# Reading a projection from PSUM with ScalarE instead of VectorE, and taking the first 16 steps of row maxima during it, in a three-layer transformer kernel

**Trace summary.** The page is one execution under the profiler, slowest core; times in us unless marked ns, Lnnn a source line. Parts: engine busy times, 40 slices in busy tenths (PEclk is TensorE's granted clock), DMA queues, the critical chain, the costliest instruction groups (busy, mean ns, idle before and its releaser), DMA issues.

```text
span 849.4 us, 11733 instructions
## 1 busy us (share of the span) xinstructions
PE 790.0 (93%) x4033; PEld 326.0 (38%) x4033; DVE 691.4 (81%) x1201; ACT 429.5 (51%) x588; POOL 441.5 (52%) x648
## 2 busy tenths in 40 slices
PE   3999999988999979999999999998999899999997
PEld 1554555543334534444433211111123344444443
DVE  5888655858999768898957699999998789878875
ACT  4795647366334224443202488786773544444442
POOL 0388878986663106856673966953902221223211
PEclk9999999999999989999999999999999999999999
DMA  9845544343210050000180102313533000000001
GB/s 364 248 136 155 167 131 120 102 123 71 62 43 1 1 222 1 0 1 1 30 115 5 32 21 56 65 34 41 57 27 30 1 1 0 1 26 25 0 1 50
DMA packets 49337, 54.54 MB, mean 64 GB/s; under 512 B 11660, under 2 KB 40316, under 8 KB 49276
## 3 DMA queue, kind: packets, MB, share of 16 engines
q1 hardware_dynamic: 41980, 47.86, 20.9%
q0 software_dynamic: 7296, 5.91, 4.4%
HBM read 41.02 MB, written 2.10 MB: 51 GB/s over the span
## 4 chain that ended last, share of the span: by engine, by line
PE 58%; DVE 27%; ACT 6%; issue 4%; POOL 4%; DMA 0%; DVEq 0%; ACTq 0%
PE ps L1559 16%; DVE work L1324 13%; PE ps L1423 11%; PE ps L1425 11%; PE ps L1424 11%; ACT work L667 3%; PE ps L1721 2%; PE ps L1694 2%; DVE wa L1164 2%; DVE wa L1175 2%; DVE wa L910 1%; PE ps L1432 1%; POOL work L542 1%; POOL wa L563 1%; PE ps L1506 1%
## 5 line engine op out<-in xcount | busy, mean ns | idle before, releaser
L1559 PE MATMUL ps<-work,wf 128*128 128x512 f16 x896 | 233.2, 384 | 10.8 <-ACT wa L748 3.9
L542 POOL TENSOR_TENSOR work<-work 128x512 f16<-128x512 f32 x56 | 64.9, 1160 | 223.5 <-ACT work L757 223.5
L1324 DVE TENSOR_REDUCE work<-ps 128x1 f16<-128x512 f32 x256 | 159.4, 683 | 9.6 <-PE ps L1694 9.3
L810 ACT ACTIVATE wa<-ps 128x1024 f32<-128x1024 f32 x128 | 126.6, 1025 | 49.5 <-PE ps L1707 49.4
L1164 DVE SCALAR_TENSOR_TENSOR wa<-ps,work,wa 128x512 f32<-128x512 f32 x168 | 125.2, 745 | 23.4 <-PE ps L1559 16.5
L1175 DVE SCALAR_TENSOR_TENSOR wa<-ps,work,wa 128x512 f32<-128x512 f32 x168 | 125.4, 746 | 14.6 <-PE ps L1559 7.7
L1559 PEld LDWEIGHTS ps<-work,wf 128*128 128x128 f16 x896 | 85.6, 99 | 126.1 <-ACT wa L748 8.9
L748 ACT ACTIVATE wa<-ps,work 128x512 f32<-128x512 f32 x112 | 76.1, 680 | 100.0 <-PE ps L1559 100.0
L1423 PE MATMUL ps<-wa,work 128*128 128x512 f16 (+1 forms) x328 | 121.0, 369 | 4.8 <-DVE wa L910 3.6
L1424 PE MATMUL ps<-wa,work 128*128 128x512 f16 (+1 forms) x328 | 120.8, 368 | 0.0
L1425 PE MATMUL ps<-wa,work 128*128 128x512 f16 (+1 forms) x328 | 120.7, 368 | 0.0
(11 more groups left out here) (151 smaller groups left out, 1182.3 us busy)
## 6 DMA issues: line engine op xcount, KB each, us to landing
work<-in_gate_z SPq DMA_DIRECT2D x28, 128.0 KB, 2.9
work<-in_gate_w SPq DMA_DIRECT2D x28, 128.0 KB, 3.0
work<-in_up_z SPq DMA_DIRECT2D x28, 128.0 KB, 2.8
work<-in_up_w SPq DMA_DIRECT2D x28, 128.0 KB, 2.9
work<-in_down_z SPq DMA_DIRECT2D x28, 128.0 KB, 3.0
work<-in_down_w SPq DMA_DIRECT2D x28, 128.0 KB, 2.2
work<-in_down_s SPq DMA_DIRECT2D x28, 128.0 KB, 3.0
work<-in_qkvw SPq DMA_DIRECT2D x1, 3072.0 KB, 10.4
```

The lines of the kernel that those rows point to most:

```text
L542: pool.tensor_tensor(h_t[b][1], h_f[b], h_t[b][0], ALU.subtract).then_inc(hf_lo, 1)
L810: act.activation(probs[kb % PB][:, t % 2, :, :], ps[:, 3 + t % 2 * 2:5 + t % 2 * 2, :], ACT.Exp, scale=HD ** -0.5).then_inc(exp_done, 1)
L1324: dve.tensor_reduce(maxima[:, p % 2, at:at + 1], ps[:, r % 3, :], AX, ALU.max).then_inc(max_done, 1)
L1559: mm = pe.matmul(ps[:, bank, :], w[:, g, ib * P:(ib + 1) * P], x_in[part][:, g, :], start=part == 0, stop=part == 1)
```

**Timings so far.**

- median of 3 runs: 852.93 us (851.91 to 853.64)
- the profiled execution's own time: 851.32 us
- its span: 849.4 us
- TensorE busy: 790.0 us (93%)
- VectorE busy: 691.4 us (81%)
- ScalarE busy: 429.5 us (51%)
- GpSimd busy: 441.5 us (52%)
- chain that ended last, by engine: PE 58%, DVE 27%, ACT 6%, issue 4%, POOL 4%

**Task.**

```python
def _L0_attn_b_ref(x, attn_qkvw, attn_qkvb, attn_ow, attn_ob):
    HEADS = 32
    B, S, H = x.shape
    hd = H // HEADS
    scale = 1.0 / np.sqrt(hd)
    qkv = x @ attn_qkvw + attn_qkvb
    qkv = qkv.reshape(B, S, 3, HEADS, hd)
    q = jnp.transpose(qkv[:, :, 0], (0, 2, 1, 3))
    k = jnp.transpose(qkv[:, :, 1], (0, 2, 1, 3))
    v = jnp.transpose(qkv[:, :, 2], (0, 2, 1, 3))
    scores = jnp.einsum('bhqd,bhkd->bhqk', q, k) * scale
    probs = jax.nn.softmax(scores, axis=-1)
    ctx = jnp.einsum('bhqk,bhkd->bhqd', probs, v)
    ctx = jnp.transpose(ctx, (0, 2, 1, 3)).reshape(B, S, H)
    return ctx @ attn_ow + attn_ob
```

**Change tried.** AHEAD goes from 12 to 16. During each of the eight query and key units of batch 1 two whole steps of scores and maxima run (four reductions) instead of three halves of steps on average. The read of these eight units from PSUM, with scale and bias, goes from VectorE to ScalarE (`Identity` with a bias), just ahead of the copy that makes the high part. The reciprocals of batch 0's sums stay at the same steps e = 80 to 83 of the exponentials (before t = 92 to 95, now t = 96 to 99). The output projections of batch 0 stay at t = 128, 132 and 136, so they fall on e = 112, 116 and 120 instead of 116, 120 and 124.

```diff
-    AHEAD = 12
+    AHEAD = 16
...
-        EARLY = ((0,), (1, 2), (3,), (4, 5), (6,), (7, 8), (9,), (10, 11))
-
         def early(n, half):
-            parts = [(t, j) for t in EARLY[n] for j in range(2)]
-            at = len(parts) // 2
-            return parts[at:] if half else parts[:at]
+            return [(2 * n + half, j) for j in range(2)]
+
+        def unit_bank(b, n):
+            return 4 + n % 4 if b == 0 else 7 if n >= 8 else 3 + n % 4
...
+            act.wait_ge(bias_loaded, 16)
             for n in range(8):
+                i = QK_ORDER[n]
+                act.wait_ge(qkv_mm, UNITS + n + 1)
+                if n >= 2:
+                    act.wait_ge(qk_lo[1], n - 1)
+                else:
+                    act.wait_ge(qk_lo[0], 7 + n)
+                act.activation(qk_full[n % 2], ps[:, unit_bank(1, n), :], ACT.Identity, scale=1.0 / WS,
+                               bias=bias_qk[:, i:i + 1]).then_inc(qkv_out, 1)
                 qk_high(1, n)
...
-                    elif b:
-                        dve.wait_ge(qk_lo[0], 7 + n)
...
             for n in range(8):
-                for t, j in early(n, 0):
-                    maxes(t, (j,))
-                qkv_evict(1, n)
-                for t, j in early(n, 1):
-                    maxes(t, (j,))
+                for half in range(2):
+                    for t, j in early(n, half):
+                        maxes(t, (j,))
             for t in range(AHEAD, STEPS):
                 maxes(t)
                 if t < AHEAD + CH:
                     qkv_evict(1, 8 + t - AHEAD)
-                if 92 <= t < 92 + CH:
+                if 80 <= t - AHEAD < 80 + CH:
                     for i in range(2):
                         dve.wait_ge(ctx_moved[i], moved(SP_PAIRS - 2 + i))
-                    part = head_sum[:, (t - 92) * P:(t - 91) * P]
+                    part = head_sum[:, (t - AHEAD - 80) * P:(t - AHEAD - 79) * P]
                     dve.reciprocal(part, part).then_inc(inv_ready, 1)
```

More of the change, by code:

```diff
@@ L1290, in _ @@
             dve.wait_ge(bias_loaded, 16)
-            def unit_bank(b, n):
-                return 4 + n % 4 if b == 0 else 7 if n >= 8 else 3 + n % 4
             def qkv_evict(b, n):
@@ L1668, in qkv_unit @@
                     pe.wait_ge(qkv_out, u)
-                bank = ps[:, 4 + n % 4 if b == 0 else 7 if n >= 8 else 3 + n % 4, :]
+                bank = ps[:, unit_bank(b, n), :]
                 for hb in range(HB):
```

**Effect.** The edit hardly moved the run time (-0.23%).

The kernel after takes 850.35 us (median of 20 runs, 847.82 to 852.75) against 852.45 us (median of 20, 851.32 to 853.64). The ratio is 0.9977, 95% interval 0.9969 to 0.9985: 2.1 us, or 0.23%, faster. The profiled execution of the kernel after took 850.46 us (span 848.6) and that of the kernel before 851.32 us (span 849.4), so the two traces hold 0.8 us of the difference.

What follows compares the result with a forecast made beforehand. TensorE was taken to bound the projection and the steps behind the last maxima, VectorE the loop between. Sum: 852.93 - 0.7 - 1.1 = 851.1 us, range 849.2 to 852.9.

Steps and rivals of the forecast that it cites:

- the loop keeps its pace: Loop of steps behind the projection: VectorE sets the pace, 10.30 us for eight steps, with no term for a change.
- The term at the end of the projection: End of batch 1's query and key projection: VectorE's read no longer precedes the last reductions, about 0.7 us saved.
- The term behind the last maxima: Exponentials behind the last maxima: last group without output projection saves 2.1 us, group gaining one loses 1.0, net 1.1 saved.
- The projection's pace: Query and key projection of batch 1: TensorE sets the pace, visits every 1.72 us, units stay at 3.44 us.
- The rival, a longer dip of TensorE's clock: Around the reciprocals, 588 to 592 us: longer or second dip of two to three microseconds gives 854.8 us; slower 0.11.

**Why the prediction of 851.1 us was near and where its sum was wrong.**

The prediction said that TensorE paces the projection of queries and keys, that the change saves 0.7 us at its end and 1.1 us behind the last row maxima, and had no term for the loop of steps between them: 1.8 us in all. Measured were 2.1 us (ratio 0.9977, 0.9969 to 0.9985). That the total lies so close is luck: the traces give 0.18 and 0.60 us for the two terms, 1.0 us less than forecast, and 1.0 us for a piece that was not in the sum. The forecast time of 851.1 us also started from 852.93 us, the median of three runs, and over 20 runs the kernel before takes 852.45 us; this is 0.5 of the 0.75 us by which 851.1 lies above the measured 850.35 us.

**The main cause is the lead, not the read.** With the lead of 16 steps and the read left to VectorE the kernel took 851.0 us, ratio 0.9982 (0.9971 to 0.9994); with the read by ScalarE and the lead of 12 it took 851.45 us, ratio 0.9995 (0.9986 to 1.0004). These intervals overlap, and the traces decide. From the start of the projection of batch 1 to the last weighing, less the stretch around the reciprocals, they give 187.96 us before, 186.49 with the lead alone (1.47 gained), 187.62 with the read alone (0.34 gained) and 186.18 with both (1.78 gained). And of what the lead brings, the larger part is a side effect, shown by a kernel that had everything of the change but the transpose of the maxima at its old place among the exponentials. It took 852.01 us, ratio 0.9995 (0.9985 to 1.0006), with 10.30 us for eight steps instead of 10.20, and 187.28 us for the same stretch, so 1.10 of the 1.78 us were gone.

**The step that failed: the loop keeps its pace.** The prediction read 10.30 us for eight steps from the trace before and had no term for a change of it. But a lead that goes from 12 to 16, with groups of eight steps, moves the transpose (one per group, 0.21 us) by half a group against the weighings. Ten groups became 0.10 us shorter, 1.0 us in all, about as much as either term of the sum was forecast to give. In the kernel before, one group on the chain of waits is:

```profile
511.57 0.03 DVE work L1329
511.61 0.10 issue
511.71 0.66 DVE work L1324
512.37 0.05 issue
512.41 0.39 PE ps L1694
512.80 0.22 PE ps L1707 x2
513.02 0.99 PE ps L1721 x8
514.01 0.37 PE ps L1694 x2
514.38 6.76 DVE work L1324 x11
521.14 0.00 issue
521.14 0.70 DVE work L1324
```

Transpose (L1329), one reduction (L1324), then scores held by it (L1694), the weighing behind them (L1721, 1.0 us), the scores behind that, and twelve reductions. In the kernel after (the reduction is L1327, the transpose L1332):

```profile
514.15 1.77 DVE work L1327 x3
...
515.94 0.69 DVE work L1327
...
516.65 0.04 DVE work L1332
...
516.79 4.24 DVE work L1327 x7
521.02 0.00 issue
521.03 1.30 DVE work L1327 x2
```

Both have thirteen reductions on the chain. The thirteen take 0.66 + 6.76 + 0.70 = 8.12 us before and 1.77 + 0.69 + 4.24 + 1.30 = 8.00 us after. What makes the difference is a short wait for scores that has gone. It is too short to be printed as idle time, and shows in the starts of single reductions. In the kernel before, the scores behind a weighing, and the reductions around them:

```profile
507.93 0.39 PE L1694 MATMUL ps<-work 48*128 48x512 f16 x1
...
507.67 0.68 DVE L1324 TENSOR_REDUCE work<-ps 128x1 f16<-128x512 f32 x1
508.35 0.69 DVE L1324 TENSOR_REDUCE work<-ps 128x1 f16<-128x512 f32 x1
508.96 0.68 DVE L1324 TENSOR_REDUCE work<-ps 128x1 f16<-128x512 f32 x1
```

The same in the kernel after:

```profile
507.79 0.39 PE L1695 MATMUL ps<-work 48*128 48x512 f16 x1
...
507.75 0.68 DVE L1327 TENSOR_REDUCE work<-ps 128x1 f16<-128x512 f32 x1
508.35 0.68 DVE L1327 TENSOR_REDUCE work<-ps 128x1 f16<-128x512 f32 x1
508.95 0.68 DVE L1327 TENSOR_REDUCE work<-ps 128x1 f16<-128x512 f32 x1
```

A reduction that nothing holds starts 0.60 us after the one ahead. In the kernel before, the one at 508.35 starts 0.68 us after it, 0.03 us behind the end of its scores (507.93 + 0.39 = 508.32), and the next one 0.61 us later: 0.10 us lost. In the kernel after, the transpose at 506.46 has already delayed VectorE by the time it gets there, TensorE has not waited for it, and the scores are ready at 507.79 + 0.39 = 508.18. So part of the transpose's time is hidden in a wait that would otherwise be there. Every one of the ten groups has two such short waits in the kernel before, in the one with the read alone and in the one with the transpose at its old place (10.30 us each), and only one in the kernel after and in the one with the lead alone (10.20 us each).

**Apart from its place, the transpose's wait for the reduction just ahead costs time.** Both kernels have this wait. With the transpose at the old place, a kernel without it took 10.17 us for eight steps and one with it 10.30 us (848.78 and 852.01 us in all). The Trainium skill (VectorE: DVE Perf Modes, section "The DRAIN you can't avoid") says of eight chained VectorE copies that a semaphore after each cost nothing extra. Here the measurement differs: a reduction lasts 0.68 us, but the next one starts 0.60 us after it where nothing holds it, and the transpose's wait for it costs 0.13 us per group.

**The term at the end of the projection was mis-sized: 0.3 instead of 0.7 us.** The prediction saw VectorE's read of the eighth unit stand ahead of the last reductions and dropped it, but TensorE also waits there for the read itself. It used to wait 0.52 us for VectorE, and now it waits 0.46 us for ScalarE's read, which ends 0.69 us after its start. The first value unit of the loop comes 29.44 us behind the VectorE memset that precedes the projection, instead of 29.75. By the first finished weighing (54.53 instead of 54.71 us) 0.18 us of this are left, since the lead by itself costs 0.16 us there (54.87 us with the lead alone).

**The term behind the last maxima was mis-sized too: 0.60 instead of 1.1 us.** The mechanism was right in both directions. The last steps of the exponentials (from step 123 on), which lost their output projection, went from 7.56 to 5.72 us, 1.84 saved (2.1 forecast). There TensorE no longer sets the pace alone: it waits 0.50 and 0.53 us for ScalarE's exponentials ahead of its scores. The group of steps 107 to 115 of the exponentials, which got a projection, went from 10.30 to 11.57 us, 1.27 lost (1.0 forecast).

**The projection's pace was right.** Two visits of pairs of scores per unit cost TensorE nothing more; the units start 3.45 us apart as before. This held even with VectorE doing four reductions and the read, so freeing VectorE there was not needed.

**The rival, a longer dip of TensorE's clock that gives 854.8 us, did not come; the dip itself is there, and it differs from run to run.** No run of the kernel after took more than 852.75 us. Around the reciprocals TensorE waits for VectorE and then works at the lower of its two clock levels for a while. From the view by stretches, 580 to 592 us of the kernel before, of the kernel after, and of the kernel with lead 16 and the read by VectorE (the figure behind the POOL count is the granted clock):

```profile
580.00:592.00 12.00, 9.04 (x52) 1.65 (x48) 10.23 (x17) 6.42 (x8) 4.48 (x11) 0.86 0.43 38
```

```profile
580.00:592.00 12.00, 9.47 (x44) 1.60 (x44) 10.26 (x17) 6.45 (x7) 5.30 (x12) 0.72 0.43 42
```

```profile
580.00:592.00 12.00, 9.43 (x44) 1.63 (x40) 10.26 (x17) 5.90 (x8) 4.12 (x10) 0.64 0.41 37
```

The two groups with the reciprocals took 25.12, 25.67 and 26.50 us in these. Yet the last two kernels, and the one with the projections four steps later (clock 0.86, 25.05 us), issue the same instructions there. So 1.45 us of difference between single executions stands for nothing but this. With the lead of 12 it is the same: 25.12 us in the kernel before and 26.18 us in the one with the read by ScalarE, which has the same instructions there. The 0.55 us by which the kernel after is longer can therefore not be laid to the change. Without these two groups the traces differ by 1.8 us up to the last weighing, inside the measured interval of 1.3 to 2.6 us. That the clock alone makes the rest of the spread between runs was not tested.

**What to carry to other kernels.**

When a pipelined loop's lead changes, work out anew which periodic instructions (a transpose, a weighing, a read once per group) now meet, and don't only count instructions: here half a group of shift gave 1.0 us, and the instructions that were moved 0.8. An extra instruction on the engine that sets the pace costs least just ahead of a place where that engine would otherwise wait for its input. Behind the last work of the pacing engine, look at which extra work of another engine fills the first free steps; placing the output projection there took back 1.03 of the 1.63 us that the free steps would have given. And where a stage has a clock dip that varies between executions, compare the other stages piece by piece, from a common starting point, before laying a difference in the total to a change.

**What the runs showed of the hardware.**

- VectorE's wait for its own last reduction ahead of a small transpose cost 0.13 us per group, where the transpose itself takes 0.21 us. Replacing it by a wait for work long done moved the kernel from 852.01 to 848.78 us (ratios 0.9995 and 0.9955), about 3 us. In the profiled executions the ten groups account for 1.3 us of that, and the two groups around the reciprocals (24.88 instead of 26.14 us, 0.26 of it by the wait, the rest with a shorter clock dip) for as much again; whether the dip is shorter in every run of that kernel is not known.
- The granted clock of the stretch from 588 to 592 us was 0.64, 0.56, 0.50, 0.50, 0.62, 0.50 and 0.67 in seven profiled executions, one of each kernel, so TensorE spent from two thirds of it to all of it at 1.2 GHz instead of 2.4 GHz. In each of them it had been little busy ahead of that, 1.7 to 2.8 of the 4 us from 584 to 588, with no single wait above 1.24 us, and there the clock was already below full in all seven (0.96 to 0.50). The Trainium skill (TensorE: Matmul & The Clock Gate, section "What's actually happening") says that the same kernel shows a different number of slow matmuls from run to run. Three of the seven kernels issue the same instructions in this stretch and had 0.56, 0.50 and 0.67, which agrees, as far as one execution of each can show it.
